# Second attention: the weighted sum over values as five wide VectorE instructions instead of ScalarE copies and VectorE multiply-adds

## What was changed

ScalarE no longer writes the first term of the weighted sum (twelve scaled copies of 128x128 a step). VectorE writes it in one instruction of 128x1536, in which the value tile is repeated over heads and outputs and the weight over the 128 columns. The terms t = 2 and t = 3, until now twelve multiply-adds of 128x128, become a product into `prod` and an addition to `o` each, of 128x1024 and of 128x512. `prod` is also the buffer of the products of queries and keys, so these now wait for the last addition. `o_first` is counted once a step instead of three times.

```diff
--- before.py
+++ after.py
@@ -1294,12 +1294,6 @@
             def weighted(n, half):
                 act.wait_ge(sh_sb, n + 1)
                 nc.scalar.activation(ex[:], shifted[:], ACT.Exp, scale=SCALE1).then_inc(ex_sb, 1)
-                act.wait_ge(pr_sb, n + 1)
-                for s in range(1, S):
-                    for j in range(QG):
-                        last = nc.scalar.activation(o[:, s - 1, j, :], kv[half][:, 0, 1, :], ACT.Copy,
-                                                    scale=pr[:, s - 1, 0, j:j + 1])
-                    last.then_inc(o_first, 1)
 
             def step(g, e):
                 first = isinstance(g, int) and g == 0
@@ -1368,6 +1362,8 @@
                 dve.wait_ge(q_ps, R * n + i + 1)
                 if i == 0:
                     dve.wait_ge(kv_sb, 2 * n + 2)
+                    if not (isinstance(n, int) and n == 0):
+                        dve.wait_ge(o_sb, 2 * n)
                 if not (isinstance(n, int) and n == 0 and i == 0):
                     dve.wait_ge(sc_sb, R * n + i)
                 nc.vector.tensor_tensor(prod[:, 0:s, :, :],
@@ -1421,17 +1417,19 @@
                     for s in (1, 2):
                         add_y(n - 1, 1 - half, s)
                 dve.wait_ge(pr_sb, n + 1)
+                if before:
+                    dve.wait_ge(ot_ps, R * n)
+                nc.vector.tensor_tensor(o[:], spread(spread(kv[half][:, 0, 1, :], 1, QG), 1, R), spread(pr[:, :, 0, :], 3, DH1),
+                                        ALU.mult).then_inc(o_first, 1)
                 for t in range(2, S):
                     if t > 2:
                         dve.wait_ge(o_sb, 2 * n + t - 2)
-                    for s in range(t, S):
-                        if t == 2:
-                            dve.wait_ge(o_first, R * n + s)
-                        for j in range(QG):
-                            last = nc.vector.scalar_tensor_tensor(out=o[:, s - 1, j, :], in0=kv[half][:, t - 1, 1, :],
-                                                                  scalar=pr[:, s - 1, t - 1, j:j + 1], in1=o[:, s - 1, j, :],
-                                                                  op0=ALU.mult, op1=ALU.add)
-                    last.then_inc(o_sb, 1)
+                    weighted = prod[:, t - 1:R, :, :]
+                    own.link(nc.vector.tensor_tensor(weighted, spread(spread(kv[half][:, t - 1, 1, :], 1, QG), 1, S - t),
+                                                     spread(pr[:, t - 1:R, t - 1, :], 3, DH1), ALU.mult))
+                    if t == 2:
+                        dve.wait_ge(o_first, n + 1)
+                    nc.vector.tensor_tensor(o[:, t - 1:R, :, :], o[:, t - 1:R, :, :], weighted, ALU.add).then_inc(o_sb, 1)
                 if before:
                     add_y(n - 1, 1 - half, 3)
 
@@ -1493,7 +1491,7 @@
                 x_low(i)
             step(0, 0)
             with dve.Fori(0, G1 // 2 - 1) as it:
-                own.enter(it, 12)
+                own.enter(it, 20)
                 for k in range(2):
                     step(2 * it + 1 + k, 1 - k)
                 own.leave(G1 // 2 - 1)
@@ -1591,7 +1589,7 @@
             def transposed(n, s):
 
                 if s == 1:
-                    pe.wait_ge(o_first, R * n + 1)
+                    pe.wait_ge(o_first, n + 1)
                 else:
                     pe.wait_ge(o_sb, 2 * n + s - 1)
                     if not (isinstance(n, int) and n == LAST):
```

## The computation

```python
def _L1_attn_ref(tokens, weight_qkv, weight_proj):   # tokens (4, 256, 512), 8 groups, 4 query heads each
    S, B, H = tokens.shape
    qkv = jnp.einsum('sbh,ph->sbp', tokens, weight_qkv).reshape(S, B, 8, 4 + 2, 128)
    q = qkv[:, :, :, :4, :].reshape(S, B, 32, 128)
    k = jnp.repeat(qkv[:, :, :, 4, :], 4, axis=2)
    v = jnp.repeat(qkv[:, :, :, 5, :], 4, axis=2)
...
    scores = jnp.where(causal, jnp.einsum('bhsd,bhtd->bhst', q, k) * scale, jnp.finfo(scores.dtype).min)
    attn = jax.nn.softmax(scores, axis=-1)
    out = jnp.einsum('bhst,bhtd->bhsd', attn, v)
...
    return jnp.einsum('sbe,he->sbh', out, weight_proj)
```

## Where the time went without the edit

| | |
|---|---|
| time, median of 3 runs | 943.81 us (942.26 to 945.2) |
| profiled execution: its time, its span | 944.51 us, 942.8 us |
| TensorE (PE) busy | 856.0 us (91%) |
| VectorE (DVE) busy | 620.8 us (66%) |
| ScalarE (ACT) busy | 446.9 us (47%) |
| GpSimd (POOL) busy | 276.7 us (29%) |
| TensorE's granted clock, mean | 0.977 of full |

### Profiler output for the unedited kernel

One profiled execution on the slowest core, in us unless ns is written; L12 is line 12 of the kernel. 1 busy time (PEld: TensorE's weight loads), 2 busy tenths in 40 slices (PEclk: granted clock), 3 DMA queues, 4 the chain that ended last, 5 costly groups with the idle time before them and its releaser, 6 DMA issues. The chain is left out here.

```text
span 942.8 us, 13953 instructions
## 1 busy us (share of the span) xinstructions
PE 856.0 (91%) x4840; PEld 707.0 (75%) x4840; DVE 620.8 (66%) x1104; ACT 446.9 (47%) x1196; POOL 276.7 (29%) x213
## 2 busy tenths in 40 slices
PE   4688989896799999899987699999999999999986
PEld 4566767674588888688867588888888888888865
DVE  6878888885574447544455656666666666666695
ACT  3698989895233333333434433333333333343433
POOL 1344535454030000000125313333333333333332
PEclk9899999998899999999998899999999999999999
DMA  8000000000032332333301020202020302010002
GB/s 282 24 23 2 24 1 0 0 2 1 23 109 92 100 100 84 118 133 100 110 12 68 19 94 1 112 1 111 0 111 0 111 0 111 0 45 1 11 1 90
DMA packets 17558, 52.51 MB, mean 56 GB/s; under 512 B 3568, under 2 KB 3568, under 8 KB 15600
## 3 DMA queue, kind: packets, MB, share of 16 engines
q1 hardware_dynamic: 17520, 52.02, 15.9%
HBM read 49.91 MB, written 2.10 MB: 55 GB/s over the span
## 5 line engine op out<-in xcount | busy, mean ns | idle before, releaser
L375 POOL TENSOR_TENSOR a_p<-a_p,a_rinv 128x1024 f32<-128x1024 f32 x64 | 94.7, 1501 | 124.0 <-DVE a_rinv L544 124.0
L415 ACT ACTIVATE a_p<-a_sc,a_nmax 128x256 f32<-128x256 f32 (+1 forms) x256 | 112.9, 449 | 14.8 <-DVE a_nmax L538 13.9
L972 DVE SCALAR_TENSOR_TENSOR f_gated<-f_th,f_ps_g 128x512 f32<-128x512 f32 x28 | 19.2, 687 | 97.5 <-ACT f_th L898 97.5
L1234 POOL TENSOR_TENSOR a_wpl<-a_p_raw,a_wph 128x512 fp32r<-128x512 f32 x32 | 40.5, 1301 | 128.2 <-ACT a_wph L1323 128.2
L220 PE MATMUL a_ps_y<-a_wpl,a_oth 128*128 128x512 f32 x188 | 75.0, 399 | 0.0
L219 PE MATMUL a_ps_y<-a_wph,a_oth 128*128 128x512 f32 x188 | 74.1, 394 | 0.6 <-issue 0.6
L221 PE MATMUL a_ps_y<-a_wph,a_otl 128*128 128x512 f32 x188 | 73.7, 392 | 0.0
L898 ACT ACTIVATE f_th<-f_ps_g 128x512 f32<-128x512 f32 x28 | 16.7, 597 | 119.7 <-PE f_ps_u L221 119.7
L1279 ACT ACTIVATE a_oth<-a_ps_t 128x512 fp32r<-128x512 f32 x46 | 27.6, 599 | 71.6 <-PE a_ps_t L1600 71.6
L701 PE MATMUL a_ps_t<-ident,a_p 128*128 128x128 f32 x384 | 56.5, 285 | 3.8 <-ACT a_pt_k L440 3.8
L1380 DVE TENSOR_REDUCE a_sc<-xr 128x12 f32<-128x1536 f32 (+2 forms) x48 | 58.2, 1213 | 0.6
(11 more groups left out here) (359 smaller groups left out, 2703.0 us busy)
## 6 DMA issues: line engine op xcount, KB each, us to landing
gu_raw<-ffn SPq DMA_DIRECT2D x28, 512.0 KB, 4.1
a_q_raw<-wqkv SPq DMA_DIRECT2D x7, 1536.0 KB, 6.9
a_p_raw<-wproj SPq DMA_DIRECT2D x8, 1024.0 KB, 4.7
d_raw<-ffn SPq DMA_DIRECT2D x28, 256.0 KB, 2.7
a_xs<-hidden SPq DMA_DIRECT2D x4, 512.0 KB, 3.6
x<-hidden SPq DMA_DIRECT2D x1, 2048.0 KB, 13.8
a_q_raw<-wqkv SPq DMA_DIRECT2D x4, 384.0 KB, 3.4
out<-a_q_raw SPq DMA_DIRECT2D x6, 256.0 KB, 2.0
```

The costliest lines, as they stand in the source:

```text
L375: nc.gpsimd.tensor_tensor(p[:, c % 2, :, :], p[:, c % 2, :, :], spread(rinv[:, c % 2, t, :], 2, p.shape[-1]), ALU.mult).then_inc(done, 1)
L415: last = nc.scalar.activation(p[:, c % 2, j, :], s[:, c % 2, j, :], ACT.Exp, bias=nmax[:, c % 2, j:j + 1], accum_out=rsum[:, c % 2, t, j:j ...
L1234: nc.gpsimd.tensor_tensor(wp2[1][:, j, :], p_raw[:, j, :], wp2[0][:, j, :].bitcast(F32), ALU.subtract).then_inc(wp_lo, 1)
```

## On the chip

The edit hardly moved the run time (+0.38%).

| | before | after |
|---|---|---|
| median of 6 runs | 943.12 us (942.26 to 945.2) | 947.68 us (945.82 to 948.91) |
| ratio, with its 95% interval | | 1.0038 (1.0025 to 1.0051): slower, by 0.4% |
| profiled execution: time, span | 944.51, 942.8 us | 946.66, 944.9 us |
| VectorE busy | 620.8 us | 654.5 us |
| ScalarE busy | 446.9 us | 389.0 us |

The two profiled executions lie 2.1 us apart, the medians 4.6 us: the one of before was slower than its median, the one of after faster. The ratio of 1.0038 is 3.6 us, with 2.4 to 4.8. The traces show the places, the timed runs the size.

The account below looks back on a forecast made before the run. TensorE was taken to set the time in the middle and VectorE at the end. The first step's -2.0 us and the end's +1.7 us summed to -0.3 us, so 943.5 us, range 940.3 to 946.3 us.

Parts of the forecast that it names:

- The gain of 2.0 us: First step of the second attention: VectorE's block starts sooner, no longer idling for ScalarE; 2.0 us faster.
- the clock behind the longer end: Last step: no loss of TensorE's clock was counted; the prediction counted clock only for the first step.
- The push at the end: Last step: the longer block and one more addition start the first subtraction at 897.4, not 895.71; +1.7 us.
- The middle is hidden: Middle of the second attention: TensorE is busy 79.56 of 80 us, so a VectorE block 2 us longer does not show.
- The block's length: VectorE's five wide instructions in a step: 1.74 + 2 x 1.22 + 2 x 0.69 = 5.6 us.
- undisturbed: First step: the block starts at 529.7 and ends at 535.3 instead of 539.6, a gain of 4.3 us.
- the engines take turns: First step: VectorE and GpSimd alternate, 529.7 + 5.6 + 5.1, so the end is near 540.4, a loss of 0.8 us.
- The second reason given for the 2.0 us: First step: shorter TensorE idle time costs less of its clock, so 2.0 us was taken over the middle of 1.75.
- The rival: First step: wide instructions stretched 2.2 times beside GpSimd, block ends 2.4 us later; with the end's 1.7, 947.9 us; slower: 0.13.

## Review

### Why the prediction was wrong

The forecast was 943.5 us, no change, with a range up to 946.3 us; measured were 947.68 us against 943.12 us, ratio 1.0038 (1.0025 to 1.0051). The main cause is the last step of the second attention. VectorE's block of five wide instructions lasts 5.6 us there where the twelve multiply-adds took 3.36 us, and the kernel's end hangs on it; with that one step put back to the narrow form and all others wide, the kernel took 943.29 us against 944.72 us before, ratio 0.9986 (0.9978 to 0.9995). With that one step alone wide it was slower, 1.0021 (1.0010 to 1.0033). In the traces the stretch from the start of the last block to VectorE's last instruction is 47.56 or 47.57 us in all four kernels whose last step is narrow, and 50.16 and 50.11 us in the two with a wide last step and nothing done about the clock.

Two steps of the prediction failed. The gain of 2.0 us that was to pay for the longer end is 0.2 us by the time the last block starts, 1.8 us less; and the clock behind the longer end, put at nothing, cost 1.14 us. The push at the end was 0.24 us smaller than forecast. Together -0.3 + 1.8 + 1.1 - 0.2 = 2.4 us, what the trace of the changed kernel has from the common starting point on (a matmul in the first step of the second attention, at 526.83 us before and 526.55 us after, up to which both kernels do the same).

**Why the wide form is longer.** A multiply-add reads value tile and sum and writes the sum in one pass. The twelve passed 1,536 elements per partition; the wide form passes 1,536 + 2 x 1,024 + 2 x 512 = 4,608, because the product and its addition are instructions of their own and because the copies came over from ScalarE. Fewer instructions saved less than that: the narrow ones followed each other every 0.28 us (3.36 / 12) for 128 elements, the wide ones took 1.22 us for 1,024 and 0.69 us for 512.

**The middle is hidden: right.** The prediction said that a block longer by 2 us does not show there. TensorE was busy 79.56 of 80 us before and after, VectorE's idle time fell from 4.91 to 2.97 us, and steps 1 to 14 wide by themselves gave a ratio of 1.0006 (0.9994 to 1.0017), and their trace, counted from the starting point, is within 0.1 us of before.

**The block's length and its push at the end: right.** The prediction put the block at 5.6 us and the push at 1.7 us. The traces have 5.59 us and 1.46 us.

**The clock at the end: left out.** The prediction counted the first step's idle time against TensorE's clock and no other. In the last step TensorE now waited 0.21 and 0.80 us for the wide instructions, and between 905 and 910 us its granted clock had a mean of 0.66 where it was 1.00 before; matmuls took 0.43 instead of 0.23 us, on the path that sets the end. That cost 1.14 us in the trace, the same in the kernel with the last step alone wide to 0.05 us. With filler transposes in TensorE's idle times, which leave the work of all other engines as it is, the clock stayed at 1.00, the trace gave the 1.14 us back, and the ratio to the kernel before fell from 1.0038 to 1.0005. The filler also covered a wait for ScalarE of 2.3 us just ahead of the slow stretch, which the kernel before had too at a clock of 1.00. That TensorE's idle time at the end brings the clock down is shown; that the two new waits by themselves tip it is argued, from the four traces with a narrow last step, in which it stayed at 1.00 from 895 to 910 us. The Trainium skill, TensorE: Matmul & The Clock Gate, section HAM oscillation — how this bites in real kernels, describes a chain of this kind, there with waits for a DMA: TensorE waits, its clock goes down, and the work behind the wait starts at the lower clock. The trace agrees in the lower clock (0.66) and the slower matmuls (0.43 us); the new waits here were short ones for VectorE (0.21 and 0.80 us).

**The gain in the first step: 2.0 us forecast, 0.4 us in the trace where TensorE resumes, 0.2 us where the last block starts.** This is the term of the sum that was mis-sized. It was the middle that was taken between "undisturbed", a gain of 4.3 us, and "the engines take turns", a loss of 0.8 us. It was nearer to turns: the block took 9.57 us, where 5.6 us is undisturbed and about 10.7 us would be turns. It began 2.9 us earlier, since it no longer waited for ScalarE, but GpSimd's subtractions began 3.5 us earlier as well and fell onto it. Its instructions took 2.31, 2.21, 1.64 and 1.64 us where their sizes want 1.22, 1.23, 0.69 and 0.69. The block ended 0.66 us earlier than before, 0.28 of which it had already brought along from the starting point. The second reason given for the 2.0 us, less lost clock, did not come either: the mean over 540 to 546 us was 0.62 before and 0.65 after. With GpSimd held back until the block was done the instructions had their usual times and the block ended at 534.68 instead of 538.97 us; that kernel took 939.55 us, ratio 0.9953 (0.9936 to 0.9970) to the kernel before. The Trainium skill, SBUF — State Buffer, section Who interferes with whom, says that a VectorE instruction with two SBUF inputs contends with a GpSimd instruction that reads SBUF, since its second input comes through the read interface that both share. The traces agree: the subtraction that reads PSUM took 0.68 us and the product with PSUM 1.74 us beside a working GpSimd (they start at 538.89 and 539.49 us), their usual times, while the block's instructions, with both inputs in SBUF, were stretched.

**The rival.** The prediction named as the strongest way to slower that the wide instructions are stretched beside GpSimd 2.2 times and end later than before, 947.9 us. That its number is close to the measured one is luck; the mechanism is not what made it: they were stretched 1.7 times (9.57 / 5.61), ended earlier than before, and the first step wide by itself gave 1.0001 (0.9989 to 1.0012).

**All traces from one starting point.** In us; the timed column is the ratio to the kernel before with its interval.

| kernel | starting point to last block | last block to last instruction | sum, against before | timed, against before |
|---|---|---|---|---|
| before | 364.23 | 47.56 | | |
| the change | 364.07 | 50.16 | +2.44 | +3.6 (2.4 to 4.8) |
| last step alone wide | 364.23 | 50.11 | +2.55 | +2.0 (0.9 to 3.1) |
| steps 1 to 14 wide | 364.17 | 47.56 | -0.06 | +0.6 (-0.6 to 1.6) |
| first step alone wide | 364.00 | 47.57 | -0.22 | +0.1 (-1.0 to 1.1) |
| all steps wide but the last | 364.04 | 47.57 | -0.18 | -1.3 (-2.1 to -0.5) |
| the change, GpSimd held back in the first step | 357.93 | 49.03 | -4.83 | -4.4 (-6.0 to -2.8) |
| the change, filler on TensorE at the end | 364.02 | 49.02 | +1.25 | +0.5 (-0.4 to 1.3) |

The traces and the timed runs agree within the intervals, except for all steps wide but the last. 49.02 and 49.03 are 47.56 plus the 1.46 us of the longer block: in these two kernels the clock costs nothing at the end.

**What stays open.** The change's own 2.4 us lie at the lower edge of what was timed (2.4 to 4.8 us), and the 4.6 us between the medians are not explained in full. In the timed runs of the changed kernel the slower ones tend to have the lower mean clock (945.82 us at 0.978, 948.91 us at 0.972), so more clock may be lost in other executions than in the profiled one. Part of the spread lies ahead of the second attention, in code that all kernels share: the starting point is reached between 525.01 and 526.83 us, in the earliest two with a clock of 1.00 over the first 100 us where the others have 0.97 or 0.98. Whether this favours one kernel over another is not shown; the 1.3 us by which the change without its last step is faster may come from there, as its trace has only 0.2 us of it behind the starting point. And the kernel before was not run with GpSimd held back. Its multiply-adds were stretched as well (7.37 against 3.36 us), so most of the gain of that wait may be had without the wide form.

### What to carry to other kernels

Where an instruction stream is made wider, count the elements that pass through the engine, not only the instructions: taking apart a fused multiply-add and taking over another engine's copies tripled them here (1,536 to 4,608), and the fixed cost saved did not pay for it. A longer block was free in the steps where another engine is the limit and was paid in the last, where the kernel's end hangs on it, so a change of this kind should be judged by step, and can be made in some steps alone. And before an engine is freed early, look at what its work releases: here ScalarE's early end released GpSimd 3.5 us earlier, again onto the very instructions that were to profit, and one wait on GpSimd turned the change from 0.4% slower into 0.5% faster.

### What the runs showed of the hardware

- VectorE and GpSimd, both on SBUF: five VectorE instructions of 5.61 us took 9.57 us and four of GpSimd's took 7.50 instead of 5.04 us. From 530.92 to 538.97 us, 8.05 us, VectorE got some 3.8 us of work done (1.22 + 1.23 + 0.69 + 0.69). Both engines lost.
- Before the change the contention in the same place was one-sided: GpSimd's four kept 5.09 us and VectorE's twelve small instructions took 7.37 instead of 3.36 us.
- With one more microsecond of waiting on TensorE, in two pieces of 0.21 and 0.80 us, the clock some ten microseconds later was 0.66 instead of 1.00 in two traces. In a third (GpSimd held back) the same two waits stood at 888 to 890 us and the clock fell at once, to 0.73 and 0.70 over 890 to 896 us. What picks the moment is not shown. The late fall cost 1.14 us, where TensorE set the pace; the early one nothing, where VectorE did.
- Holding GpSimd back by 3.8 us let TensorE resume 4.3 us earlier and start the last block 6.5 us earlier: the other 2.2 us were clock behind TensorE's wait, which fell from 5.10 to 1.11 us (clock over 540 to 546 us: 0.65 against 1.00).
